# A macaron block on 8 cores: the first products taken from x without its scale, with rstd applied behind them

## What was changed

Layernorm's scale is one factor a token, so it can be put behind any product that is linear in the token. The mean is taken off ahead of the product where x is fresh (the first feed-forward: ScalarE writes xc = mean - x), and by centered weights elsewhere (the weights multiplied by I - 1/128, worked out on TensorE in the first feed-forward). Every first layer, that of the first cycle too, is now z, scaled on VectorE, turned back on TensorE, and given to gelu with the bias b1. rstd enters q and k through tables of cosine and sine scaled for each token, and v at its copy. The token mean for gf is a product of x with rstd on TensorE instead of a reduction on VectorE. xn is still made for the state on GpSimd, later in VectorE's order. The orders of TensorE, ScalarE, VectorE and GpSimd (second state of both halves ahead of the last twists) are changed, and so are the dummy products.

```diff
-WARM = (9, 2, 1), 9, (2, 3, 2, 11), 6
-START_WARM = 3, 4
+WARM = 8, (1, 4, 1), (2, 3, 2), 6
+START_WARM = 2, 1, 3
@@ rotate
-            table = lambda name: lg(name).unsqueeze(1).to_broadcast([P, 2, BLOCK])
+            table = lambda name: {"cos": token_cos, "sin": token_sin}[name][:].unsqueeze(1).to_broadcast([P, 2, BLOCK])
@@ GpSimd, feed_forward
                 for a in range(2):
                     state(n, 1, a, out2, tw1, out1, "out2_done")
+                for a in range(2):
                     pool.wait_ge(s(f"out2_done{a}"), n + 1)
                     twist(tw2, out2, a, "tw2_done", w("half_sign"))
@@ VectorE
-            def sum_tokens(n, a):
-                dve.wait_ge(s(f"xT_done{a}"), 2 * n + 1)
-                nc.vector.tensor_reduce(gm[:, a:a + 1], xT[:, a], AX_X, ALU.add).then_inc(s(f"gm_done{a}"), 1)
+            def scaled(n, dst, src, t):
+                if n == 0:
+                    return nc.vector.tensor_scalar(dst[:, t], src, rstd[:, t:t + 1], -1.0, ALU.mult, ALU.mult)
+                return nc.vector.tensor_scalar(dst[:, t], src, rstd[:, t:t + 1], None, ALU.mult)
 
             def take_z(n, a):
+                dve.wait_ge(s(f"ln_rstd{a}"), 2 * n + 1)
                 for k in range(HALF_T):
-                    dve.wait_ge(s(f"zu_ready{a}"), HALF_T * n + k + 1)
-                    last = nc.vector.tensor_tensor(zb[:, HALF_T * a + k], first_layer(a)[:, k, 0], w("b1row"), ALU.add)
+                    dve.wait_ge(s(f"z_ready{a}"), HALF_T * n + k + 1)
+                    scaled(n, z[0], first_layer(a)[:, k, 0], HALF_T * a + k).then_inc(s(f"z_done{a}"), 1)
+            def take_mean(n):
+                dve.wait_ge(s("gm_ready"), n + 1)
+                nc.vector.tensor_copy(gm[:], ps[:, GLOBAL, MEAN_COL:MEAN_COL + 1]).then_inc(s("gm_done"), 1)
@@ feed_forward on VectorE
-                for a in range(2):
-                    sum_tokens(n, a)
-                take_z(n, 0)
+                if n == 0:
+                    normalise(0, 0, xs[0])
+                take_z(n, 0)
+                take_z(n, 1)
+                take_mean(n)
+                if n:
+                    normalise(2, 0, xs[2])
+                normalise(2 * n, 1, xs[2 * n])
+                take_u(n, 0)
@@ between the first feed-forward and attention, VectorE
-            for a in range(2):
-                normalise(1, a, xs[1])
-
+            def scale_tables(a):
+                dve.wait_ge(s(f"ln_rstd{a}"), 2)
+                by_tile = lambda v: v.rearrange("p (n t c) -> p n t c", n=2, t=T)[:, :, tiles(a)]
+                rows = rstd[:, tiles(a)].unsqueeze(1).unsqueeze(3).to_broadcast([P, 2, HALF_T, 4 * DH // 2])
+                nc.vector.tensor_tensor(by_tile(token_cos[:]), by_tile(lg("cos")), rows, ALU.mult)
+                nc.vector.tensor_tensor(by_tile(token_sin[:]), by_tile(lg("sin")), rows, ALU.mult).then_inc(s("tables_ready"), 1)
@@ ahead of the second feed-forward, VectorE
-            residual(0)
-            dve.wait_ge(s("y2_done"), 1)
-            token_stats(2, 0, xs[2])
-            ...
-            for a in range(2):
-                normalise(2, a, xs[2])
+            for a in range(2):
+                residual(a)
+            for a in range(2):
+                dve.wait_ge(s("y2_done"), a + 1)
+                moments(2, a, xs[2])
@@ ScalarE, v
-            copy(vst[:, :, :, 0:DH].rearrange("p t h d -> p (t h) d"),
-                 ps[:, V_BANK, :].rearrange("p (n d) -> p n d", d=DH)).then_inc(s("v_done"), 1)
+            for t in range(T):
+                last = nc.scalar.activation(vst[:, t, :, 0:DH], ps[:, V_BANK, P * t:P * t + P].rearrange("p (h d) -> p h d", d=DH),
+                                            ACT.Copy, scale=rstd[:, t:t + 1])
+            last.then_inc(s("v_done"), 1)
@@ TensorE
-            def transpose_x(call, a):
-                for k in range(HALF_T):
-                    pe.wait_ge(s(f"xn_done{a}"), HALF_T * call + k + 1)
-                    last = nc.tensor.transpose(ps[:, CHAIN[a], P * k:P * k + P], xn[:, HALF_T * a + k], w("ident"))
-                last.then_inc(s(f"xT_ready{a}"), 1)
+            def transpose_x(call, a, k):
+                t = HALF_T * a + k
+                if call == 0:
+                    pe.wait_ge(s(f"xc_done{a}"), k + 1)
+                elif call == 1:
+                    pe.wait_ge(s(f"y_done{a}"), k + 1)
+                else:
+                    pe.wait_ge(s("y2_done"), a + 1)
+                one = nc.tensor.transpose(ps[:, CHAIN[a], P * k:P * k + P], (xc, xs[1], xs[2])[call][:, t], w("ident"))
+                if k == HALF_T - 1:
+                    one.then_inc(s(f"xT_ready{a}"), 1)
+            def mean(n):
+                for t in range(T):
+                    pe.wait_ge(s(f"ln_rstd{t // HALF_T}"), 2 * n + 1)
+                    last = nc.tensor.matmul(ps[:, GLOBAL, MEAN_COL:MEAN_COL + 1], (xc, xs[2])[n][:, t], rstd[:, t:t + 1],
+                                            start=(t == 0), stop=(t == T - 1))
+                last.then_inc(s("gm_ready"), 1)
+            def center_weights():
+                pe.wait_ge(s("cqkv_done"), 1)
+                nc.tensor.matmul(ps[:, GLOBAL, CENTERED_COL:CENTERED_COL + 2 * D], center[:], w1both, start=True, stop=True)
+                ...
+            def fourth_cycle():
+                keep_warm(START_WARM[0], P)
+                transpose_half(2, 0)
+                keep_warm(START_WARM[1], P)
+                transpose_half(2, 1)
+                keep_warm(START_WARM[2], P)
+                product_z(1, 0)
+                product_z(1, 1)
+                turn_half(1, 0, 0)
+                mean(1)
+                product_u(1, 0, 0)
+                turn_half(1, 0, 1)
+                layer2(CYCLES, 0)
+                global1(1)
+                ...
```

More of the change, by code:

```diff
@@ L140, in macaron_kernel @@
         xT = sb("xT", [P, 2, HS])
-        z = [None] + [sb(f"z{i}", [P, T, D]) for i in (1, 2)]
-        us, zb = sb("us", [P, T, D]), sb("zb", [P, T, D])
+        xc = sb("xc", [P, T, D])
+        z = [sb(f"z{i}", [P, T, D]) for i in range(3)]
+        u = [sb(f"u{i}", [P, T, D]) for i in range(2)]
         h1, h2, h3 = sb("h1", [P, 2, HS]), sb("h2", [P, 2, P]), sb("h3", [65, 2, P])
         cc = sb("cc", [P, 3, 2, 2])
-        gm, gh1, gh2, gth = sb("gm", [P, 2]), sb("gh1", [64, 1]), sb("gh2", [32, 1]), sb("gth", [P, 1])
+        gm, gh1, gh2, gth = sb("gm", [P, 1]), sb("gh1", [64, 1]), sb("gh2", [32, 1]), sb("gth", [P, 1])
         s0 = sb("s0", [P, HALF_T])
@@ L187, in macaron_kernel @@
         for a in range(2):
-            for name in ("ln_stats ln_mv ln_var ln_rstd xn_done xT_ready xT_done gm_done L1_ready h1_done L2_ready h2_done L3_ready "
-                         "h3_done L4_ready th_done zu_ready zb_done us_done c_done z_done u_done out1_done out2_done state_mul "
+            for name in ("ln_stats ln_mv ln_var ln_rstd xc_done xn_done xT_ready xT_done L1_ready h1_done L2_ready h2_done L3_ready "
+                         "h3_done L4_ready th_done z_ready u_ready us_done c_done z_done u_done out1_done out2_done state_mul "
                          "tx_done tw1_done tw2_done acc_done y_done").split():
@@ L423, in next_z @@
             def next_z(n, c, a):
[L425 to L428, removed]
+                dve.wait_ge(s(f"{('us_done', 'u_done')[c]}{a}"), n + 1)
+                dve.wait_ge(s(f"z_done{a}"), HALF_T * (CYCLES * n + c + 1))
                 for k in range(HALF_T):
                     t = HALF_T * a + k
[L431 to L432 removed]
+                    nc.vector.scalar_tensor_tensor(z[c + 1][:, t], u[c][:, t], cc[:, c, a, k:k + 1], z[c][:, t],
+                                                   ALU.mult, ALU.add).then_inc(s(f"z_done{a}"), 1)
             def next_u(n, a):
[L436 removed]
                 for k in range(HALF_T):
[L438 to L439 removed]
+                    t = HALF_T * a + k
+                    last = nc.vector.scalar_tensor_tensor(u[1][:, t], z[0][:, t], cc[:, 0, a, k:k + 1], u[0][:, t],
+                                                          ALU.mult, ALU.subtract, reverse1=True)
                 last.then_inc(s(f"u_done{a}"), 1)
@@ L478, in feed_forward @@
                     next_z(n, 1, a)
+                if n == 0:
+                    dve.wait_ge(s("cqkv_ready"), 1)
+                    nc.vector.tensor_copy(centered_qkv[:], ps[:, GLOBAL, CENTERED_COL:CENTERED_COL + 3 * D]).then_inc(s("cqkv_done"), 1)
                 for a in range(2):
@@ L598, in take_xT, with subtract_mean @@
                 copy(xT[:, a], chain(a, P, HS)).then_inc(s(f"xT_done{a}"), 1)
+            def subtract_mean(a, k):
+                t = HALF_T * a + k
+                act.wait_ge(s(f"ln_mv{a}"), 1)
+                nc.scalar.activation(xc[:, t], xs[0][:, t], ACT.Identity, bias=mv[:, t, 0:1], scale=-1.0).then_inc(s(f"xc_done{a}"), 1)
             def gelu1(it, a):
                 act.wait_ge(s(f"L1_ready{a}"), HALF_T * (it + 1))
```

(156 more changed lines are left out.)

45 lines of the change are left out of this document (20 added, 25 removed).

## What the kernel has to compute

```
ln(x)   = (x - mean(x)) / sqrt(var(x) + 1e-5)          # over 128 features
x = x + 0.5 * ffn(ln(x));  x = x + attn(ln(x));  x = x + 0.5 * ffn(ln(x))

ffn(x):                                                 # gelu is the exact one
    gf  = sigmoid(gelu(gelu(mean_tokens(x) @ g1 + gb1) @ g2 + gb2) @ g3 + gb3)
    out = x
    repeat 3 times:
        tf  = sigmoid(gelu(gelu(gelu(out @ w1 + b1) @ w2 + b2) @ w3 + b3) @ w4 + b4)
        c   = 0.1 + adaptive_range * (0.7*gf + 0.3*tf - 0.5) * 2
        out = out + c * twist(out)     # twist: [o_r,o_i,p_r,p_i] -> [p_r,-p_i,-o_r,o_i]

attn(x): q, k, v = x @ w_qkv.T, 16 heads of 8; rope on q and k; softmax(q k^T / sqrt(8)) v; @ w_out.T
```

## Where the time went without the edit

| | |
|---|---|
| time, median of 3 | 114.41 us (114.38 to 114.62) |
| the profiled execution, its own time | 114.19 us |
| its span, slowest of 8 cores | 112.4 us (others 111.7 to 112.1) |
| busy: TensorE, VectorE, ScalarE, GpSimd | 89%, 68%, 64%, 40% of the span |
| chain that ended last: TensorE, GpSimd, ScalarE, VectorE | 38%, 20%, 15%, 14% |
| first feed-forward (identity and w1 landed, to its last x) | 7.0 to 24.7 us |
| second layernorm to attention's last product | 24.7 to about 90 us |
| third layernorm and second feed-forward | about 90 to 110.3 us |

### One profiled run, no edit

One profiled execution on the slowest core, in us unless ns is written; L12 is line 12 of the kernel. 1 busy time (PEld: TensorE's weight loads), 2 busy tenths in 40 slices (PEclk: granted clock), 3 DMA queues, 4 the chain that ended last, 5 costly groups with the idle time before them and its releaser, 6 DMA issues.

```text
span 112.4 us, 2059 instructions; the slowest of 8 cores (111.7 to 112.4 us)
## 1 busy us (share of the span) xinstructions
PE 99.8 (89%) x747; PEld 48.8 (43%) x751; DVE 76.5 (68%) x184; ACT 71.6 (64%) x158; POOL 45.4 (40%) x92
## 2 busy tenths in 40 slices
PE   5959999976979598899899999999999999999980
PEld 2335766634823333333224332213434735576650
DVE  4672497295649979998999889794503395179652
ACT  4126464752184289999999998989977504645550
POOL 8361299933059999940101010100000037049980
PEclk9999999999999999999999999999999999999997
DMA  2942000000000000000000000000000000000002
GB/s 79 134 113 114 0 0 6 3 0 0 0 0 6 6 0 0 0 0 0 0 0 6 0 0 0 6 0 0 0 0 6 0 0 0 0 0 9 0 0 93
DMA packets 1018, 1.63 MB, mean 14 GB/s; under 512 B 112, under 2 KB 752, under 8 KB 1008
## 3 DMA queue, kind: packets, MB, share of 16 engines
q1 hardware_dynamic: 720, 0.99, 3.3%
q10 hardware_dynamic: 288, 0.51, 2.1%
HBM read 1.23 MB, written 0.26 MB: 13 GB/s over the span
## 4 chain that ended last, share of the span: by engine, by line
PE 38%; POOL 20%; ACT 15%; DVE 14%; DMA 5%; issue 4%; SPq 0%; DVEq 0%; POOLq 0%
PE ps L936 12%; ACT probs L708 9%; PE ps L920 6%; POOL out L302 5%; DMA smalls<-small 5%; POOL tw L291 5%; POOL out L299 4%; DVE nmax L534 4%; PE ps L898 3%; ACT qkst L591 3%; PE ps L871 3%; PE ps L754 2%; DVE x L454 2%; PE ps L741 2%; PE ps L731 2%
## 5 line engine op out<-in xcount | busy, mean ns | idle before, releaser
L534 DVE TENSOR_REDUCE nmax<-ps 128x2 f32<-128x1024 f32 x32 | 37.5, 1218 | 4.0 <-PE ps L898 4.0
L708 ACT ACTIVATE probs<-ps 128x512 f32<-128x512 f32 x64 | 33.6, 612 | 3.0 <-PE ps L920 2.8
L731 PE MATMUL ps<-warm 128*128 128x128 bf16 (+1 forms) x147 | 25.4, 298 | 1.3 <-POOL warm L278 1.1
L920 PE MATMUL ps<-qmst,qkst 64*128 64x512 bf16 x64 | 17.5, 381 | 0.7 <-ACT qmst L591 0.2
L936 PE MATMUL ps<-probs,vst 128*32 128x512 f32 (+1 forms) x160 | 16.9, 516 | 0.2
L731 PEld LDWEIGHTS ps<-warm 128*128 128x128 bf16 x151 | 12.7, 106 | 9.5 <-issue 4.2
L898 PE MATMUL ps<-qkst 64*128 64x512 bf16 x64 | 13.3, 382 | 1.0 <-DVE qkst L525 0.6
L283 POOL TENSOR_TENSOR rstd<-var,minus_half 128x2 f32<-128x2 f32 x6 | 4.2, 706 | 23.9 <-DVE var L383 23.8
L920 PEld LDWEIGHTS ps<-qmst,qkst 64*128 64x128 bf16 x64 | 4.9, 93 | 13.9 <-ACT probs L708 10.3
L871 PE MATMUL ps<-ident_bf,tok 128*128 128x128 bf16 x96 | 8.1, 220 | 2.4 <-POOL tok L255 1.5
L591 ACT ACTIVATE xT<-ps 128x256 f32<-128x256 f32 x6 | 2.2, 383 | 11.8 <-PE ps L736 11.8
(11 more groups left out here) (102 smaller groups left out, 153.9 us busy)
## 6 DMA issues: line engine op xcount, KB each, us to landing
larges<-large SPq DMA_DIRECT2D x1, 384.0 KB, 3.0
smalls<-small ACTq DMA_DIRECT2D x1, 369.0 KB, 6.1
out<-x SPq DMA_DIRECT2D x2, 128.0 KB, 1.8
smalls<-small SPq DMA_DIRECT2D x1, 196.0 KB, 5.8
x<-x ACTq DMA_DIRECT2D x1, 128.0 KB, 3.2
x<-x SPq DMA_DIRECT2D x1, 128.0 KB, 3.0
```

The lines of the kernel that those rows point to most:

```text
L534: nc.vector.tensor_reduce(nmax[:, p, lt], ps[:, bank:bank + 2, :], AX_X, ALU.max, negate=True).then_inc(s("s_used"), 1)
L708: nc.scalar.activation(probs[:, of % SLOTS, S * at:S * at + S], ps[:, bank, :], ACT.Exp, scale=SCALE)\
L731: nc.tensor.matmul(ps[:, bank, 0:columns], warm[:, 0:P], warm[:, 0:columns], start=True, stop=True)
L920: last = nc.tensor.matmul(ps[:, bank, :], qkst[rows, p, 1, P * at:P * at + P], qmst[rows, p, :], start=True, stop=True)
```

## Expected

Latency was taken as the bound: a chain over four engines, none the limit by itself. Gains of 0.5 + 1.8 + 2.4 + 0.2 = 4.9 us, less 0.4 us for collisions and v, gave 109.9 us (108.5 to 111.9).

## Measured

Change in run time: +10.8%.

The kernel became slower: 126.86 us (median of 4, 126.53 to 131.83) against 114.39 us, a ratio of 1.108 with a 95% interval of 1.104 to 1.113. The ratios here leave out executions in which the chip was in a slower state, as in that of 131.83 us. The profiled execution took 126.53 us; its slowest core (3) has a span of 124.8 us, the others 118.5 to 124.3.

The account below looks back on a forecast made before the run.

Parts of the forecast that it names:

- First feed-forward, 0.3 us gained by the first coupling: First feed-forward: narrower product, scaling and turn replace the wide first layer; two steps longer, TensorE's share shorter, 0.3 us gained.
- Rotation 1.8 us earlier: Between feed-forward and attention: turning and projecting run beside moments and rstd, only table scalings follow rstd; 1.8 us gained.
- the four copies of v: Attention's v: four copies in place of one cost ScalarE about 0.5 us, mostly aside of the chain.
- Second feed-forward, 2.4 us gained to its coupling: First residual to first coupling: x is turned and multiplied while moments run, 9.8 us becomes about 7.4, 2.4 us gained.
- 0.2 us gained at the end of each feed-forward: End of both feed-forwards: both states come before the last twists, 0.2 us gained in each.
- The strongest way to the other side: TensorE at half clock in layernorms and early attention, longer chain costing 1 us per feed-forward: 115.5 us; slower given 0.04.
- the 4.9 us: Whole kernel: forecast gains summed, 0.5 + 1.8 + 2.4 + 0.2, before 0.4 us left for collisions and v.

## Afterwards

### Why the prediction was wrong

Forecast were 109.9 us (108.5 to 111.9) with a chance of 0.94 for faster; measured were 126.86 us, 10.8% slower than before.

The step that failed is a term that the sum put near nothing: the stretch from the first coupling of each feed-forward to its last x. The forecast had it 0.2 us shorter and named no reason why the sums in it should cost what they did before; it became 5.5 and 6.0 us longer (10.94 to 16.43 us, 10.15 to 16.10). The next largest miss is the first cycle, forecast 0.3 us shorter and measured 5.3 us longer.

The main cause is a change of place that the forecast didn't look at: the second product u was moved from PSUM to SBUF, because it has to be scaled by rstd. The sums z + c*u then have both of their inputs in SBUF, and they are issued at the same coupling that starts GpSimd's product and sum for the state. In the changed kernel a pair of them took 1.61 us where it had taken 0.61, each ending with one of GpSimd's instructions; the chain of first layer, gelus and tanh hangs on them. While TensorE waited for them, its granted clock fell from full to half (1.24 of 2 us busy from 108 to 110 us, clock 0.50 from 110), which made the rest of the feed-forward longer. With u in SBUF, and its copy moved ahead of the first sums for that, the kernel before took 124.8 us in place of 114.2, a loss of 10.6 us; with u put back into PSUM, the changed kernel fell from 126.9 to 119.9 us. The Trainium skill ("SBUF — State Buffer", "Who interferes with whom") says that a two-input VectorE instruction with both inputs in SBUF contends with GpSimd's reads; by that rule a wait could have been foreseen from the place of the operands, and the trace agrees (1.61 us a pair beside GpSimd's two instructions, 0.61 us where GpSimd is idle).

The second cause is in the constants: 8 dummy products at the start in place of 12, so that TensorE is idle for 1.59 us until the weights land, in place of 0.96. With 8 in place of 12 alone, the kernel before took 119.6 us in place of 114.7; with the start of the kernel before alone (9 dummy products, then 2 and 1) the changed kernel took 123.4 us. Both put back gave 7.3 of the 12.5 us: with u in PSUM and that older start the changed kernel took 119.6 us as the median of six (115.2 to 120.2), since in each execution two to four cores still ran part of the time at half clock, while the others took no longer than the kernel before. With more dummy products at the start and in the later cycles as well it took 114.8 us, the same as before (ratio 0.999). So the new order loses the clock at further waits, unless dummy products fill them. The amounts can't be added up (10.6 and 4.9 us alone in the kernel before), since both causes end in the same halved clock; how much of the 10.6 us is the wait itself and how much the clock stays open.

Point by point:

- First feed-forward, 0.3 us gained by the first coupling, as TensorE's share gets shorter: wrong also without these two causes. With u in PSUM and the older start, on a core at full clock, the first coupling came 7.61 us behind the first weights in place of 5.88, 1.7 us later. The step took TensorE's work as the measure and left out the order. From the landed weights to the first gelu 1.79 us became 2.92, with the scaling, the turn and the mean's products (0.95 us) ahead of the turn; from that gelu to the second layer 0.53 us became 1.04, as the second layer stood behind a wait of 0.71 us for the mean's copy. This split is read from rows and not tested.
- Rotation 1.8 us earlier: right; from last x to rotation 4.70 us became 2.98, a gain of 1.7. Attention passed it on unchanged (60.84 us in both), and the four copies of v cost nothing that the end saw.
- Second feed-forward, 2.4 us gained to its coupling: the mechanism was right, the size 1.8 us (9.83 to 8.06). The rstd of the two halves came 2.5 and 3.4 us behind the residual, as forecast (2.5 and 3.5); what follows it took 4.7 us where the forecast left 3.9. Nothing of it reached the end, as the stretch behind it grew by 6.0 us.
- 0.2 us gained at the end of each feed-forward, with both states ahead of the last twists: not seen; on a core at full clock, with u in PSUM and the older start, 10.94 became 11.05 us and 10.15 became 10.31.
- The strongest way to the other side named a halved clock in the layernorms and early attention, beside a longer chain in both feed-forwards, and came to 115.5 us. The halved clock came, but in other places: attention took its 60.84 us as before and the stretch to the rotation got shorter, while the clock fell in the first cycle and behind the couplings. For the start alone it cost 4.9 us in the kernel before. In the row of the clock in the page before, all slices but the last stood at 9, so nothing there warned of it; but that four of twelve dummy products were taken out where TensorE waits for a transfer was in the diff.
- The sum without the long sums and the halved clock, read on a core at full clock of the changed kernel with u in PSUM and the older start: -0.5 (weights landing) + 1.7 + 0.1 - 1.7 - 1.8 + 0.2 = -2.0 us, which is the 110.4 us of that core against 112.4. So even a core that escaped both won less than half of the 4.9 us, and 0.5 us of it is only the weights' landing.

### What to carry to other kernels

When a tensor moves from PSUM to SBUF, look at every VectorE instruction with two full-size inputs that reads it, and at what GpSimd does at that moment: two inputs in SBUF can make the pair run one after the other, here 1.61 us in place of 0.61. One input kept in PSUM avoided it, and the scaling in place took as long as the one to SBUF (0.36 and 0.35 us).

In a latency-bound chain on TensorE, an added wait can be paid twice, as here: once as itself and once through the clock behind it. Check a change of dummy products on all cores and in several executions, as one fallen core sets the time. And count a new chain in each engine's order, not by engine totals.

### What the runs showed of the hardware

- The recorded start of a waiting VectorE instruction isn't the time at which it gets its inputs: the long sums start 0.04 us ahead of GpSimd's product in the trace and still end behind it. Nor does VectorE always lose: before, GpSimd's last twists took 1.17 us in place of 0.78 a pair where VectorE's sum acc<-out,x (both inputs in SBUF) ran beside the first of them.
- The granted clock on record can miss a fall. On core 4 after, it reads 1.00 from 9 to 18 us, while the second layer's four passes took 0.70 us; they take 0.44 on cores at full clock and 0.70 on core 3, whose record says 0.50. Core 4, the window and the row:

```profile
12.00:15.00 3.00, 3.00 (x15) 1.91 (x14) 0.35 (x1) 1.39 (x6) 1.38 (x4) 1.00 0.00 0
```

```profile
14.85 0.70 PE L843 MATMUL ps<-h,smalls 128*64 128x128 f32 x4
```

  The Trainium skill ("TensorE: Matmul & The Clock Gate", "Seeing it yourself") warns that such events have been unreliable on trn2; this core agrees. A known matmul's duration is the safer reading.
- The same program loses the clock on some cores and not on others: with 8 dummy products at the start in the kernel before, cores of one execution had spans from 111.8 to 116.8 us, with first couplings 5.5 to 8.9 us behind the weights.
